# The first stage of an attention and feed-forward layer on eight cores: another order of its projection products and of its loads

## The diff under test

A pair of chunks, own (n) and other (n+1), is now one list of 22 jobs: kv and kr of the own chunk, q 0 to 3, kv and kr of the other chunk, q 4 to 11. Tiles of chunk n+1 stand behind jobs 1 to 4 of the list, those of chunk n+2 behind jobs 13 to 16; xt's two buffers are given out by XSLOT, so that a chunk's buffer is the one whose last reader is done. The host lays wkvd and wqd out by output block, each kv block and each three q blocks come with a semaphore of their own, the first weights wait for the first tile of x, the first two parts of wqd for the second and third normalized tile, and the constants are loaded behind the second transpose, on two semaphores that are waited for where they are first read. The store of the own chunk's xt is an event (xs) behind job 6. In the second stage the eight loads of kvcn share two semaphores.

```diff
-    w["wqd"] = _tiles(a(inputs["L0_attn_wq_down"]).T, 128, QR)
-    w["wkvd"] = _tiles(a(inputs["L0_attn_wkv_down"]).T, 128, KVR)
+    w["wqd"] = a(a(inputs["L0_attn_wq_down"]).reshape(NRQ, 128, NDC, 128).transpose(3, 0, 2, 1).reshape(128, NDC * QR))
+    w["wkvd"] = a(a(inputs["L0_attn_wkv_down"]).reshape(NRKV, 128, NDC, 128).transpose(3, 0, 2, 1).reshape(128, NDC * KVR))
...
-            consts_in, kvw_in, qw_in = sem("a_consts_in"), sem("a_kvw_in"), sem("a_qw_in")
+            ident_in, nw_in, kvw_in, krw_in, qw_in = sem("a_ident_in"), sem("a_nw_in"), sems("a_kvw_in", 4), sem("a_krw_in"), sems("a_qw_in", 4)
...
                     ev += [("L1", 0, t), ("L2", 0, t)]
-                for n, c in enumerate(CSEQ):
-                    is_own = c < 4
-                    kvj = [("kv", rc) for rc in range(NRKV)] + [("kr", 0)]
-                    jobs = ([("q", r) for r in range(6)] + kvj + [("q", r) for r in range(6, 12)]
-                            if is_own else kvj)
+                for n in range(0, 8, 2):
+                    kv = [("kv", rc) for rc in range(NRKV)] + [("kr", 0)]
+                    jobs = ([(n, j) for j in kv + [("q", r) for r in range(4)]] + [(n + 1, j) for j in kv]
+                            + [(n, ("q", r)) for r in range(4, 12)])
                     after = {i: [] for i in range(len(jobs))}
-                    if is_own:
-                        if n > 0:
-                            after[1].append(("kc", n - 1))
-                            after[2].append(("kd", n - 1))
-                            after[4].append(("ka", n - 1))
-                        after[12].append(("kc", n))
-                        after[13].append(("kd", n))
-                        after[14].append(("ka", n))
-                        for t in range(4):
-                            after[4 * t].append(("L1", n + 1, t))
-                            after[4 * t + 1].append(("L2", n + 1, t))
-                    else:
-                        after[1].append(("qc", n - 1))
-                        after[2].append(("qd", n - 1))
-                        if n < 7:
-                            for t in range(4):
-                                after[t].append(("L1", n + 1, t))
-                                after[t + 1].insert(0, ("L2", n + 1, t))
-                    for j, job in enumerate(jobs):
-                        ev.append(("job", n, job))
+                    if n > 0:
+                        after[2] += [("qc", n - 2)]
+                        after[4] += [("qd", n - 2)]
+                    after[5].append(("kc", n))
+                    after[6].append(("xs", n))
+                    after[7].append(("kd", n))
+                    after[8].append(("ka", n))
+                    after[14].append(("kc", n + 1))
+                    after[16].append(("kd", n + 1))
+                    after[17].append(("ka", n + 1))
+                    for t in range(4):
+                        after[t + 1] += [("L1", n + 1, t), ("L2", n + 1, t)]
+                        if n + 2 < 8:
+                            after[t + 13] += [("L1", n + 2, t), ("L2", n + 2, t)]
+                    for j, (m, job) in enumerate(jobs):
+                        ev.append(("job", m, job))
                         ev += after[j]
-                ev += [("kc", 7), ("kd", 7), ("ka", 7)]
+                ev += [("qc", 6), ("qd", 6)]
...
+            XSLOT = {0: 0, 1: 1, 2: 1, 3: 0, 4: 0, 5: 1, 6: 1, 7: 0}
+            XUSE = {n: sum(XSLOT[m] == XSLOT[n] for m in range(n)) for n in range(8)}
+            XPAST = {n: max([m for m in range(n) if XSLOT[m] == XSLOT[n]], default=None) for n in range(8)}
...
-                for out_, in_ in ((i16, i16_d), (i32, i32_d), (mask, mask_d), (qnw, qnw_d), (kvnw, kvnw_d)):
-                    e.dma_start(out=out_[:], in_=in_).then_inc(consts_in, 16)
-                for _, n, t in kinds("L2"):
+                for n, t in XN:
                     g.wait_ge(xn_done, XN[n, t])
-                    if n >= 2:
-                        g.wait_ge(job_done, LASTJOB[n - 2])
-                        if CSEQ[n - 2] < 4:
-                            g.wait_ge(xn_out[((n - 2) // 2) % 2], 16 * ((n - 2) // 4 + 1))
-                    e.dma_start_transpose(out=r3(xt[n % 2][:], NDC)[:, :, t * 128:(t + 1) * 128],
-                                          in_=xn[(n * 4 + t) % 2][:]).then_inc(xt_in[(n % 2) * 4 + t], 16)
+                    if XPAST[n] is not None:
+                        g.wait_ge(job_done, LASTJOB[XPAST[n]])
+                        if CSEQ[XPAST[n]] < 4:
+                            m = XPAST[n] // 2
+                            g.wait_ge(xn_out[m % 2], 16 * (m // 2 + 1))
+                    e.dma_start_transpose(out=r3(xt[XSLOT[n]][:], NDC)[:, :, t * 128:(t + 1) * 128],
+                                          in_=xn[(n * 4 + t) % 2][:]).then_inc(xt_in[XSLOT[n] * 4 + t], 16)
+                    if (n, t) == (0, 1):
+                        for out_, in_ in ((qnw, qnw_d), (kvnw, kvnw_d)):
+                            e.dma_start(out=out_[:], in_=in_).then_inc(nw_in, 16)
+                        for out_, in_ in ((i32, i32_d), (i16, i16_d), (mask, mask_d)):
+                            e.dma_start(out=out_[:], in_=in_).then_inc(ident_in, 16)
...
-                H = NDC * KVR // 2
-                for z in range(2):
-                    e.dma_start(out=wkvd[:, z * H:(z + 1) * H], in_=wkvd_d[:, z * H:(z + 1) * H]).then_inc(kvw_in, 16)
-                e.dma_start(out=wkr[:], in_=wkr_d).then_inc(kvw_in, 16)
+                H = NDC * 128
+                g.wait_ge(x_in[0], 16)
+                for z in range(4):
+                    e.dma_start(out=wkvd[:, z * H:(z + 1) * H], in_=wkvd_d[:, z * H:(z + 1) * H]).then_inc(kvw_in[z], 16)
+                e.dma_start(out=wkr[:], in_=wkr_d).then_inc(krw_in, 16)
                 H = NDC * QR // 4
                 for z in range(4):
-                    e.dma_start(out=wqd[:, z * H:(z + 1) * H], in_=wqd_d[:, z * H:(z + 1) * H]).then_inc(qw_in, 16)
+                    if z < 2:
+                        g.wait_ge(xn_done, 2 + z)
+                    e.dma_start(out=wqd[:, z * H:(z + 1) * H], in_=wqd_d[:, z * H:(z + 1) * H]).then_inc(qw_in[z], 16)
...
-                    elif ev_[0] == "L2" and ev_[2] == 3 and CSEQ[ev_[1]] < 4:
+                    elif ev_[0] == "xs":
                         n = ev_[1]
                         c = CSEQ[n]
                         for t in range(4):
-                            g.wait_ge(xt_in[(n % 2) * 4 + t], 16 * (n // 2 + 1))
-                        e.dma_start(out=xnscr[c * 128:(c + 1) * 128, :], in_=xt[n % 2][:]).then_inc(
+                            g.wait_ge(xt_in[XSLOT[n] * 4 + t], 16 * (XUSE[n] + 1))
+                        e.dma_start(out=xnscr[c * 128:(c + 1) * 128, :], in_=xt[XSLOT[n]][:]).then_inc(
...
-                g.wait_ge(kvw_in, 48)
                 g.wait_ge(ones_set, 1)
-                g.wait_ge(consts_in, 80)
...
-                            g.wait_ge(xt_in[(n % 2) * 4 + t], 16 * (n // 2 + 1))
+                            g.wait_ge(xt_in[XSLOT[n] * 4 + t], 16 * (XUSE[n] + 1))
                         if job[0] == "q":
-                            g.wait_ge(qw_in, 64)
+                            g.wait_ge(qw_in[job[1] // 3], 16)
+                        elif job[0] == "kv":
+                            g.wait_ge(kvw_in[job[1]], 16)
+                        else:
+                            g.wait_ge(krw_in, 16)
                         if job[0] == "kv":
...
-                                wt = wkvd[:, dc * KVR + job[1] * 128:dc * KVR + (job[1] + 1) * 128]
+                                wt = wkvd[:, (job[1] * NDC + dc) * 128:(job[1] * NDC + dc + 1) * 128]
                             elif job[0] == "kr":
                                 wt = wkr[:, dc * 128:(dc + 1) * 128]
                             else:
-                                wt = wqd[:, dc * QR + job[1] * 128:dc * QR + (job[1] + 1) * 128]
-                            mm = e.matmul(bank(n, job)[:], wt, xt[n % 2][:, dc * 512:(dc + 1) * 512],
+                                wt = wqd[:, (job[1] * NDC + dc) * 128:(job[1] * NDC + dc + 1) * 128]
+                            mm = e.matmul(bank(n, job)[:], wt, xt[XSLOT[n]][:, dc * 512:(dc + 1) * 512],
...
-                        g.wait_ge(rb_done, n + 1 if ev_[0] == "qc" else n)
+                        g.wait_ge(rb_done, n + 2 if ev_[0] == "qc" else n)
...
-                g.wait_ge(consts_in, 80)
...
                             r = job[1]
+                            g.wait_ge(nw_in, 32)
                             g.wait_ge(sq_done, SQ[(n,) + job])
...
+                        g.wait_ge(ident_in, 48)
+                        g.wait_ge(nw_in, 32)
-                            g.wait_ge(xt_in[(pn % 2) * 4 + pt_], 16 * (pn // 2 + 1))
+                            g.wait_ge(xt_in[XSLOT[pn] * 4 + pt_], 16 * (XUSE[pn] + 1))
```

(11 more changed lines are left out.)

## What the kernel has to compute

```python
xn = _layernorm(x, axis=-1)                              # x: 4 x 4096 x 2048
q_c = _rms_norm(xn @ wq_down.T, q_norm_w)                # rank 1536
kv_c = _rms_norm(xn @ wkv_down.T, kv_norm_w)             # rank 512
k_rope_shared = (xn @ wk_rope.T).reshape(bs, seq_len, 1, D_ROPE)
...                                                      # wq_up, wq_rope, wkv_up; rotary embedding; 16 heads
probs = softmax(where(causal, q @ k.T * scale, -inf))
s = (probs @ v) @ wo.T
g = silu(((silu(xn @ gate_w.T * gate_s) * (xn @ up_w.T * up_s)) @ down_w.T) * down_s)
x = x + s * g
```

## Baseline

| what | before |
|---|---|
| median of 3 timed runs | 4331.59 us |
| lowest and highest of the 3 | 4033.95 and 4541.92 us |
| the profiled execution: its time | 4067.85 us |
| its span (core 2, the slowest; the eight: 4004.2 to 4066.2) | 4066.2 us |
| PE busy over the span | 3611.0 us (89%) |
| DVE, ACT, POOL busy | 1869.0, 1135.4, 1054.6 us |
| first 580 us: PE busy per 40 slices | slices 1 to 6 of `0787769999...` |

### Its profile

The page is one execution under the profiler, slowest core; times in us unless marked ns, Lnnn a source line. Parts: engine busy times, 40 slices in busy tenths (PEclk is TensorE's granted clock), DMA queues, the critical chain, the costliest instruction groups (busy, mean ns, idle before and its releaser), DMA issues.

```text
span 4066.2 us, 62139 instructions; the slowest of 8 cores (4004.2 to 4066.2 us)
## 1 busy us (share of the span) xinstructions
PE 3611.0 (89%) x21385; PEld 1865.6 (46%) x21776; DVE 1869.0 (46%) x3600; ACT 1135.4 (28%) x1528; POOL 1054.6 (26%) x1523
## 2 busy tenths in 40 slices
PE   0787769999879999999999999998999679889999
PEld 0333225555545555555555555554555334334444
DVE  1534432223346665566665666665665132223223
ACT  1212211111234444444443444443443100000000
POOL 0211120101314444444344444444342200000000
PEclk9878779999989999999999999999999889999999
DMA  9434426343689889989899888999899676896566
GB/s 195 120 111 137 130 72 168 113 126 121 175 168 147 145 138 158 142 141 151 135 151 143 147 146 141 155 149 135 134 145 142 160 194 174 222 236 208 180 207 197
DMA packets 861042, 626.22 MB, mean 154 GB/s; under 512 B 705856, under 2 KB 759360, under 8 KB 850496
## 3 DMA queue, kind: packets, MB, share of 16 engines
q1 hardware_dynamic: 738288, 333.21, 40.4%
q0 software_dynamic: 96528, 208.21, 27.5%
q10 hardware_dynamic: 25920, 80.80, 6.7%
HBM read 429.61 MB, written 124.78 MB: 136 GB/s over the span
## 4 chain that ended last, share of the span: by engine, by line
PE 78%; DMA 12%; DVE 3%; issue 2%; SPq 2%; ACT 2%; POOL 0%; DVEq 0%; ACTq 0%; POOLq 0%
PE ps_u L1073 14%; PE ps_g L1073 14%; PE bk L1350 11%; PE ps_o L1058 6%; PE ps_s L1038 5%; PE ps_s L1041 5%; PE ps_mm L367 4%; PE ps_p L718 4%; PE bk L1365 4%; DMA pt<-pp 3%; PE ps_p L730 3%; PE ps_kv L367 3%; PE ps_p L723 3%; DMA oc<-oscr 2%; PE ps_r L702 2%
## 5 line engine op out<-in xcount | busy, mean ns | idle before, releaser
L1156 ACT ACTIVATE pp<-ps_s,bia,scq 128x1024 bf16<-128x1024 f32 (+3 forms) x640 | 687.5, 1075 | 1038.4 <-DVE bia L1102 561.5
L1096 DVE TENSOR_REDUCE nmx<-ps_s 128x1 f32<-128x1024 f32 (+3 forms) x640 | 678.6, 1060 | 562.7 <-PE ps_s L1041 351.5
L1073 PE MATMUL ps_u<-xc,uw 128*128 128x512 bf16 x2728 | 631.7, 381 | 4.8 <-PE ps_o L1058 0.2
L1073 PE MATMUL ps_g<-xc,gw 128*128 128x512 bf16 x2726 | 629.4, 380 | 4.7
L1350 PE MATMUL bk<-b,ar 128*128 128x512 bf16 x1726 | 382.3, 381 | 36.3 <-DMA ar<-hscr 34.0
L1038 PE MATMUL ps_s<-hd 128*128 128x512 bf16 x1215 | 330.7, 350 | 93.7 <-ACT pp L1156 75.5
L1073 PEld LDWEIGHTS ps_u<-xc,uw 128*128 128x128 bf16 x2816 | 269.7, 98 | 294.7 <-issue 6.7
L1073 PEld LDWEIGHTS ps_g<-xc,gw 128*128 128x128 bf16 x2816 | 269.2, 98 | 293.1 <-issue 3.9
L986 POOL TENSOR_SCALAR ost<-oacc,linv 128x128 bf16<-128x128 f32 x256 | 154.7, 604 | 868.3 <-DVE linv L1119 864.7
L1058 PE MATMUL ps_o<-hd,pt 128*128 128x129 bf16 x4352 | 360.1, 222 | 4.4 <-DMA pt<-pp 3.0
L1041 PE MATMUL ps_s<-kro,hd 128*128 128x512 bf16 x1279 | 346.0, 353 | 0.1
(11 more groups left out here) (139 smaller groups left out, 3822.4 us busy)
## 6 DMA issues: line engine op xcount, KB each, us to landing
ar<-hscr SPq DMA_DIRECT2D x154, 512.0 KB, 5.8
xb<-xk ACTq DMA_DIRECT2D x32, 1024.0 KB, 6.0
oc<-oscr SPq DMA_DIRECT2D x32, 1024.0 KB, 10.4
hscr<-hst POOLq DMA_DIRECT2D x110, 256.0 KB, 3.7
gw<-gateP POOLq DMA_DIRECT2D x176, 128.0 KB, 5.8
uw<-upP POOLq DMA_DIRECT2D x176, 128.0 KB, 6.4
vscr<-stv SPq DMA_DIRECT2D x64, 264.0 KB, 2.4
hd<-vscr POOLq DMA_DIRECT2D x128, 132.0 KB, 4.8
```

Of the source, the lines that this page charges most:

```text
L1073: mm = e.matmul(bk[:], W[:, dc * 128:(dc + 1) * 128], xc[hf][:, dc * 512:(dc + 1) * 512], start=(dc == 0), stop=(dc == NDC - 1))
L1096: e.tensor_reduce(nmx[n % 8][:], r3(ps_s[n % 2][:], 2)[:, :, 0:w], AX.XY, ALU.max, negate=True)._wait_ge(sc_done, n + 1).then_inc(max_set, 1)
L1156: e.activation(r3(pp[n % NP][:, 0:2 * w], 2), r3(ps_s[n % 2][:], 2)[:, :, 0:w], AF.Exp, bias=bia[n % 8][:], scale=scq[:, i:i + 1])._wait_g ...
```

## Expected

PE's waits in the first stage (start, next own chunk's tiles, diagonal) and its slow clock after them were to decide. Opening, pairs and clock sum to 75 us, from the middle of 4,034 and 4,068 to 3,975 us, range 3,890 to 4,270.

## Timing with the edit

Run time stayed within half a per cent, up by 0.38%.

| | before | changed |
|---|---|---|
| median of 18 timed runs | 4038.97 us | 4056.93 us |
| profiled execution: time, span | 4067.85, 4066.2 us | 4058.91, 4057.3 us |
| ratio to before, 95% interval | | 1.0038, 1.0025 to 1.005 |

The changed kernel is 0.4% slower, some 15 us, where 75 us less had been forecast. On a second chip (the last experiment) the changed kernel measured 1.0018 of before (0.999 to 1.0046), so that it is slower at all is clear on one chip only; that the 75 us did not come is clear on both.

A forecast was written before the change was run, and what follows sets the result against it.

The forecast's parts named there:

- the waits for the diagonal: First stage: PE's 37 us of waiting stay, as the diagonal is still made behind the same job as its matmul.
- the keys' scaling: First stage: now stands one job ahead of the next kv job; counted with the 37 us that stay.
- The opening: Start of the first stage: PE starts at 65 to 85 us instead of 94.1, first pair gains 20 to 25 us.
- The wait for the next own chunk's tiles: Pairs of the first stage: falls from 19 to some 8 us per pair, 30 to 35 us over three pairs.
- The clock: First stage: fewer long gaps give back perhaps a fifth of 98 us lost below full clock, 20 us.
- The 98 us: First stage: clock loss, PE busy 387 us where its matmuls would take 289 us at a granted 1.00.
- The 387 us of PE: First stage: PE's busy time before the change, taken as running below full clock after each wait.
- the 289 us: First stage: time of its 1,408 matmuls at a granted 1.00, 0.205 us each.
- The way to slower: Pairs: both halves miss tiles by 15 to 20 us; 25 us more in four pairs, about 4,150 us; slower 0.10.
- The basis of 4,051 us: Whole kernel: starting time for the forecast, the middle of 4,034 and 4,068 us.

The follow-up runs named there:

- the last experiment: The changed kernel as is, and with its store behind job 10 instead of 6, on one chip: 1.0018 and 1.0003 of before, medians 4053.0 and 4049.4 us.

## Looking back

### Why the prediction was wrong

The main cause: the change puts the normalization of four tiles behind four jobs (products of 16 matmuls) in a row, twice in every pair of chunks (blocks of 512 rows) and ahead of the keys' diagonal, the small matrix (dg) that VectorE makes and PE has to wait for. A tile holds VectorE and ScalarE in a loop of 9.2 us, a job takes PE 3.45 us, so PE came to wait 116.5 us for the diagonal where it had waited 46.8. That and 12.8 us more for the scaled keys outweigh the 60.3 us that it waits less for turned tiles (xt): the stage's products end 24.9 us later, and the kernel takes 1.0038 times as long (1.0025 to 1.005). It was shown by shortening the loop: with the tiles' statistics taken over a quarter of the columns, 1.9 us less a tile, the diagonal's waits fell by 27.4 us and the kernel by 23.4 us against the same kernel with whole statistics. It is the loop and not the diagonal's place that counts: with the diagonal put ahead of the tiles in the second half of the pair its waits of 21 us fell to 4.1, PE waited 38 us a core for free banks instead, and nothing was gained. The Trainium skill says, in "PSUM — Partial Sum Buffer", section "Engine vs sequencer instructions", that the queues of ScalarE, VectorE and GpSimd are strictly first in, first out; the trace agrees, for the diagonal of 0.87 us stood at 200.5 us behind statistics that had begun at 171.4, 180.7 and 189.6 us.

Point by point:

- The step that failed: the waits for the diagonal, 37 us, were to stay as they were, because it is still made behind the same job as its matmul. The diagonal and its matmul did stay together, but what stands ahead of them in VectorE's queue was not counted. In the old own chunk the four tiles were spread over 14 jobs and the diagonal waited 4 to 7 us; the new list has them behind jobs 1 to 4 and 13 to 16, and seven of its eight waits are 10 to 21 us. The term was 0 and measured +69.7 us. The same step had the keys' scaling, one job ahead of the next key job, cost nothing; it measured +12.8 us, read from the trace and not tried alone.
- The opening: PE was to start at 65 to 85 us and the first pair to gain 20 to 25 us. PE starts at 92.7 us for 93.7, the term was nothing. The prediction had named the contention of transposes and weight casts and still counted on an earlier start. The query weights are let go by the second and third normalized tile, when the first transposes are under way, and one of those took 32.9 us. With these weights held until the third transpose had landed PE started at 57.1 us, but then the next chunk's transposes and loads waited for them (one wait for turned tiles was 30.3 us on one core), and the stage ended only 7 us earlier. The Trainium skill, "DMA: Bandwidth & Descriptors", section "Queues, rings and completion order", has each DMA engine take its queues in turn, a packet at a time; the transposes that slow down beside the casts agree with that in kind, while no run here shows the turns.
- The wait for the next own chunk's tiles was to shrink by 30 to 35 us, since more jobs cover it: right in kind and too small. It fell by 60.3 us; PE was also held at the diagonal while the tiles came, and no run separates the two.
- The clock, 20 us to be given back as a fifth of 98 us: nothing came. The 98 us were too many. The 387 us of PE were read on core 2, whose granted clock was down to 0.81 in that one execution, as on all of its die; cores 4 to 7 of the same execution were busy 347.8 us, the changed kernel 348.6. And the 289 us set against them took 0.205 us a matmul from a window that also holds short matmuls of 128x1; at 3.45 us a job the 88 jobs take 304 us.
- The way to slower was seen in late tiles and slow restarts. The time did end on that side, by 15 us, through the diagonal.
- The basis of 4,051 us was also some 16 us above the 4035 us, the median of before. The range of 3,890 to 4,270 us holds the measured time by its width, drawn from runs 508 us apart, and not by its mechanism.

What stays open: the store of the own chunk's tiles, moved next to a transpose, stretched that transpose to 26.8 us and was stretched itself to 25.3; on one chip the kernel with that store moved away was 3.6 us faster, inside the intervals. With the two halves of a tile's normalization one job apart as well the same meeting cost much: 44.7 us of waits for tiles a core with it, 9.8 without, 1.0066 (1.0043 to 1.0088) against 0.9975 (0.995 to 1.0) of before, each on its own chip.

Nor is it settled how much of the stage's lateness reaches the end of the kernel. With the store moved away the diagonal still costs 114.9 us and the stage's products end at 575.0 us, 18.4 later than before, yet the kernel measured 0.9986 (0.9962 to 1.001) and 1.0003 (0.9974 to 1.0032) of before on two other chips, and only the first chip has a trace of before. The gain from the shorter loop is free of this, as both kernels ran on one chip: 23.8 us at the end of the stage, 23.4 us in the kernel. And no run spread the four tiles evenly over the eleven jobs of a half.

### What to carry to other kernels

When products are moved to hide a wait, count per half of the schedule what every in-order queue has to do between two points that PE waits for: here 4 x 9.2 us of VectorE and ScalarE against 4 x 3.45 us of PE. A wait that only changes its name when an event is moved (diagonal, bank, transpose) belongs to a longer chain; shorten the chain's loop, or spread its rounds over the time in which the engine is idle (19.5 us ahead of the burst here); letting no copy wait for a square that stands behind a long activation would be a way to shorten it. Neither was tried here. Before a clock term goes into a sum, compare cores of both dies in the same execution.

### What the runs showed of the hardware

The store of 2 MB from GpSimd's queue and a DMA transpose in flight together stretched each other: on three cores of one execution (5 to 7) the store landed after 21 to 25 us, where it takes 6.6 us on every core once it is moved away, and the transpose after 26 to 27 us instead of 8 (the median); on the other five cores neither took more than some 15 us. After a wait of 7.9 us for a bank PE ran 16 matmuls in 5.79 us at a granted 0.61 (the window from 201 to 207 us on core 4, the diagonal moved), near the lower of its levels, 1.2 GHz; after a wait of 1.4 us the same 16 took 3.61 us at a granted 1.00, the upper one, 2.4 GHz. In that kernel PE's busy time in the stage was 365 us for 349, though its waits were shorter in sum.
